# Scales looked at later, coefficients on SyncE's DMA queue, feed-forward pieces in column strips, alternating key tiles, residuals added on TensorE

### What is the reference?

```python
q_amp = softplus(x @ Wq_amp.T); q_phi = pi * tanh(x @ Wq_phi.T)          # keys the same
q_amp = q_amp / sqrt(mean(q_amp ** 2, per head) + 1e-6)
q_cos, q_sin = q_amp * cos(q_phi), q_amp * sin(q_phi)
scores = (q_cos . k_cos + q_sin . k_sin) / sqrt(8) * exp(score_log_scale)[head]
scores = where(causal, scores, -inf)
x = layernorm(x + softmax(scores) @ v @ Wo.T)
h = gelu(butterfly(x @ W_exp + b_exp, up_weights, 512) + up_bias)
y = butterfly(h, down_weights, 512) @ W_con + b_con + down_bias
x = layernorm(x + y)
```

### What was edited?

- The DVE's look at the scales moves from ahead of the first `bound` to behind `bound(2)`. PE takes phases(0) ahead of amplitudes(2) to (4); ACT takes tanh and sines unit by unit.
- The three loads of butterfly coefficients move from GpSimd's to SyncE's queue, ahead of the feed-forward and tail loads, which wait for them.
- The spreads come after slots 0, 1 and 7 instead of 3, 4 and 9; 20 matmuls on zeros run before the first scores; the feed-forward steps move to later slots.
- Key tiles are taken in the order of `KT_ORDER`; a query tile's sums are complete at `tile_ends`.
- The steps' matmuls and transposes are written as four matmuls of 32 output rows each (`by_strips`); a transpose becomes a matmul against the identity.
- Both residuals and the output biases are added in PSUM by matmuls; layernorm reads PSUM. `xq` is no longer loaded.
- hidden(0) moves from the step list to behind o_turn(1); `finish` has other numbers of matmuls on zeros.

```diff
 SOFTPLUS_IS_LINEAR = 20.0
+KT_ORDER = (0, 1, 2, 3, 4, 5, 6, 7, 8, 14, 9, 15, 10, 13, 12, 11)
 V_ORDER = (3, 0, 4, 1, 2)
-SPREAD_AT = ((("spread", 2), 3), (("spread", 3), 4), (("spread", 4), 9))
-
-STEPS = ((("up_lo", 0), 15), (("up_lo", 1), 16), (("up_mid", 0), 18), (("up_mid", 1), 19), (("up_turn",), 27), (("down_mid",), 32),
-         (("o_turn", 0), 33), (("down_lo",), 34), (("attn_turn", 0), 35), (("wo", 0), 36), (("x1_turn", 0), 39), (("hidden", 0), 44), (("o_turn", 1), 44))
+SPREAD_AT = ((("spread", 2), 0), (("spread", 3), 1), (("spread", 4), 7))
+
+STEPS = ((("up_lo", 0), 19), (("up_lo", 1), 20), (("up_mid", 0), 21), (("up_mid", 1), 22), (("up_turn",), 28), (("o_turn", 0), 32),
+         (("down_mid",), 34), (("attn_turn", 0), 35), (("wo", 0), 36), (("down_lo",), 37), (("x1_turn", 0), 40))
+WARM = 20
...
 def make_slots():
     slots = []
-    for kt in range(KT):
+    for kt in KT_ORDER:
...
-def layer(nc, xT, xq, w_in, wo, log_scale, log_scale_rows, lead, max_lead, up_x, down_x, lo_coef, mid_coef, hi_coef,
+def layer(nc, xT, w_in, wo, log_scale, log_scale_rows, lead, max_lead, up_x, down_x, lo_coef, mid_coef, hi_coef,
...
         first_slot.setdefault(sl.kt, sl.n)
-    begins = {first_slot[TILES[u][0]]: u for u in range(NU)}
-    second_half = first_slot[P // EDGE]
+    begins = {min(first_slot[kt] for kt in TILES[u]): u for u in range(NU)}
+    tile_ends = [max(sl.n for sl in slots if sl.kt < (t + 1) * P // EDGE) for t in range(QT)]
...
     spreads = [("spread", u) for u in range(2, NU)]
-    end_order = [("attn_turn", 1), ("wo", 1), ("y", 0), ("x1_turn", 1), ("y", 1)]
+    end_order = [("o_turn", 1), ("attn_turn", 1), ("wo", 1), ("y", 0), ("x1_turn", 1)]
...
         def mean_at(u):
...
+
+        def hidden_bank(t, b):
+            return ps_s[:, 0, b * P:(b + 1) * P] if t == 0 else ps_s[:, b, 0:P]
+
+        def y_bank(t):
+            return ps_m[:, misc["y", 0][0], :] if t == 0 else ps_o[:, 1, :]
...
         def head_rows(h):
...
             sp.dma_start(lead_sb[:, :], lead).then_inc(lead_loaded, 16)
-            sp.wait_ge(x_loaded[NU - 1], 16)
+            sp.dma_start(lo_sb[:, :, :, :, :], lo_coef).then_inc(coef_loaded, 16)
+            sp.dma_start(mid_sb[:, :, :, :, :], mid_coef).then_inc(coef_loaded, 16)
+            sp.dma_start(hi_sb[:, :, :, :, :], hi_coef).then_inc(coef_loaded, 16)
+            sp.wait_ge(coef_loaded, 16 * 3)
...
             sp.dma_start(up_feat[:, :, :], up_x).then_inc(ffn_loaded, 16)
-            sp.dma_start(xq_sb[:, :, :], xq.rearrange("(t p) d -> p t d", p=P)).then_inc(tail_loaded, 16)
...
             sp.dma_start(up_bias_sb[:, :], up_bias).then_inc(tail_loaded, 16)
-            for i in (0, 1):
-                sp.dma_start(out_bias_sb[:, i, :], out_biases[i:i + 1, :].broadcast_to([P, D])).then_inc(tail_loaded, 16)
+            sp.dma_start(out_bias_sb[:, :], out_biases).then_inc(tail_loaded, 16)
...
+            def by_strips(m, lhsT, rhs):
+
+                for c in range(STRIPS):
+                    rows = slice(32 * c, 32 * (c + 1))
+                    ins = pe.matmul(m[rows, :], lhsT[:, rows], rhs, start=True, stop=True)
+                return ins
...
             def mean_squares(u):
...
             def values_stand(u):
...
+
+            def residual(m, xt):
+
+                for c in range(STRIPS):
+                    rows = slice(32 * c, 32 * (c + 1))
+                    pe.matmul(m[rows, 0:D], xt[:, rows], ident[:, :], start=True, stop=False)
...
             def step(s):
...
                     for i in (0, 1):
-                        ins = pe.matmul(m[:, i * (D + 1):(i + 1) * (D + 1)], wide[:, 0, 2 * s[1] + i, :], up_feat[:, 2 * s[1] + i, :], start=True, stop=True)
+                        ins = by_strips(m[:, i * (D + 1):(i + 1) * (D + 1)], wide[:, 0, 2 * s[1] + i, :], up_feat[:, 2 * s[1] + i, :])
...
                     for b in range(HB):
-                        ins = pe.matmul(m[:, b * D:(b + 1) * D], wide[:, 1, b, :], down_feat[:, b, :], start=True, stop=True)
+                        ins = by_strips(m[:, b * D:(b + 1) * D], wide[:, 1, b, :], down_feat[:, b, :])
...
                 elif k == "up_turn":
...
                     for b in range(HB):
-                        ins = pe.transpose(m[:, b * P:(b + 1) * P], up_feat[:, b, 0:D], ident[:, :])
+                        ins = by_strips(m[:, b * P:(b + 1) * P], up_feat[:, b, 0:D], ident[:, :])
...
                 elif k == "o_turn":
...
                             pe.wait_ge(sums_taken, 2 + blk // 2)
-                        ins = pe.transpose(m[:, blk * P:(blk + 1) * P], o_sb[:, t, blk * P:(blk + 1) * P], ident[:, :])
+                        ins = by_strips(m[:, blk * P:(blk + 1) * P], o_sb[:, t, blk * P:(blk + 1) * P], ident[:, :])
...
                 elif k == "attn_turn":
                     taken(("o_turn", s[1]))
-                    full(s, pe.transpose(fill(s)[:, 0:P], attn[:, s[1], :], ident[:, :]))
+                    full(s, by_strips(fill(s)[:, 0:P], attn[:, s[1], :], ident[:, :]))
                 elif k == "wo":
+                    pe.wait_ge(tail_loaded, 16 * 3)
+                    q = slice(s[1] * P, (s[1] + 1) * P)
+                    m = fill(s)
+                    residual(m, xT_sb[:, q])
                     taken(("attn_turn", s[1]))
-                    pe.wait_ge(tail_loaded, 16 * 5)
-                    full(s, pe.matmul(fill(s)[:, 0:D], attnT[:, s[1] * P:(s[1] + 1) * P], wo_sb[:, :], start=True, stop=True))
+                    for c in range(STRIPS):
+                        rows = slice(32 * c, 32 * (c + 1))
+                        ins = pe.matmul(m[rows, 0:D], attnT[:, q][:, rows], wo_sb[:, :], start=False, stop=True)
+                    full(s, ins)
                 elif k == "x1_turn":
-                    pe.wait_ge(x1_ready, s[1] + 1)
-                    full(s, pe.transpose(fill(s)[:, 0:P], x1[:, s[1], :], ident[:, :]))
-                elif k == "hidden":
-                    taken(("up_turn",))
-                    taken(("x1_turn", s[1]))
-                    m = fill(s)
-                    for b in range(HB):
-                        ins = pe.matmul(m[:, b * P:(b + 1) * P], up_w[:, b * P:(b + 1) * P], x1T[:, s[1] * P:(s[1] + 1) * P], start=True, stop=True)
-                    full(s, ins)
+                    taken(("wo", s[1]))
+                    full(s, by_strips(fill(s)[:, 0:P], x1[:, s[1], :], ident[:, :]))
                 elif k == "y":
                     taken(("down_lo",))
-                    if s[1] == 0:
-                        taken(("hidden", 0))
-                    m = fill(s)
+                    taken(("x1_turn", s[1]))
+                    pe.wait_ge(tail_loaded, 16 * 3)
+                    pe.wait_ge(consts_ready, 2)
+                    m = fill(s) if s[1] == 0 else y_bank(1)
+                    pe.matmul(m[:, 0:D], bias_ones[:, :], out_bias_sb[:, :], start=True, stop=False)
+                    pe.matmul(m[:, 0:D], x1T[:, s[1] * P:(s[1] + 1) * P], ident[:, :], start=False, stop=False)
                     for b in range(HB):
-                        if s[1]:
-                            pe.wait_ge(hid_ready, b + 1)
-                        ins = pe.matmul(m[:, 0:D], hidT[:, s[1], b, :], down_feat[:, b, :], start=(b == 0), stop=(b == HB - 1))
-                    full(s, ins)
+                        pe.wait_ge(hid_ready, 1 + s[1] * (b + 1))
+                        ins = pe.matmul(m[:, 0:D], hidT[:, s[1], b, :], down_feat[:, b, :], start=False, stop=(b == HB - 1))
+                    ins.then_inc(y_made, 1)
...
             def scores(sl):
                 if sl.n == 0:
-                    pe.wait_ge(first_placed, 16 * 2 * len(PRODUCTS))
...
                     pe.wait_ge(normed, 1)
+                    keep_warm(ps_s[:, 0, :], WARM)
+                    pe.wait_ge(first_placed, 16 * 2 * len(PRODUCTS))
...
                                             prob[:, sl.n % NPROB, h % 2, col + lo - a:col + hi - a], start=False,
-                                            stop=(sl.kt == (t + 1) * P // EDGE - 1 and blk == H // GH - 1))
+                                            stop=(sl.n == tile_ends[t] and blk == H // GH - 1))
...
             def row_maxima():
...
             def finish():
-                keep_warm(ps_o[:, 0, :], 5)
+                step(("o_turn", 1))
+                taken(("up_turn",))
+                taken(("x1_turn", 0))
+                for b in range(HB):
+                    ins = pe.matmul(hidden_bank(0, b), up_w[:, b * P:(b + 1) * P], x1T[:, 0:P], start=True, stop=True)
+                ins.then_inc(hid_made, 1)
                 step(("attn_turn", 1))
-                keep_warm(ps_o[:, 0, :], 7)
...
                 step(("y", 0))
-                keep_warm(ps_o[:, 0, :], 14)
+                keep_warm(ps_o[:, 0, :], 10)
                 step(("x1_turn", 1))
-                keep_warm(ps_o[:, 0, :], 7)
+                keep_warm(ps_o[:, 0, :], 5)
...
                 for b in range(HB):
```

(94 more changed lines are left out.)

### What did one profiled run look like?

The page is one execution under the profiler, slowest core; times in us unless marked ns, Lnnn a source line. Parts: engine busy times, 40 slices in busy tenths (PEclk is TensorE's granted clock), DMA queues, the critical chain, the costliest instruction groups (busy, mean ns, idle before and its releaser), DMA issues.

```text
span 102.2 us, 3679 instructions; the slowest of 8 cores (97.5 to 102.2 us)
## 1 busy us (share of the span) xinstructions
PE 79.8 (78%) x1374; PEld 54.7 (54%) x1375; DVE 60.1 (59%) x132; ACT 56.3 (55%) x85; POOL 42.9 (42%) x93
## 2 busy tenths in 40 slices
PE   2998767969135899999984999999999819998400
PEld 1553433759022477676653654667767718697300
DVE  4683747699999039999803289986334203244510
ACT  0522549999919415969770399696757733102100
POOL 4994766978788888789600000000002000020220
PEclk9999999999955559999998599999999998599995
DMA  1974767002722710565723000000000000000010
GB/s 20 264 199 136 238 121 247 18 6 61 194 63 57 203 49 6 142 169 127 207 63 79 2 6 0 6 6 0 6 0 10 6 0 6 0 0 0 20 31 25
DMA packets 7591, 7.14 MB, mean 70 GB/s; under 512 B 1232, under 2 KB 6624, under 8 KB 7568
## 3 DMA queue, kind: packets, MB, share of 16 engines
q1 hardware_dynamic: 6752, 5.84, 22.1%
q0 software_dynamic: 240, 0.74, 2.0%
q10 hardware_dynamic: 576, 0.27, 1.1%
HBM read 3.17 MB, written 0.13 MB: 32 GB/s over the span
## 4 chain that ended last, share of the span: by engine, by line
PE 29%; issue 23%; DVE 14%; ACT 12%; DMA 9%; SPq 3%; ACTq 2%; POOL 2%; DVEq 1%; POOLq 1%
PE ps_o L506 9%; DMA scale_sb<-log_scale 7%; ACT prob L656 7%; PE ps_s L480 5%; PE ps_o L378 2%; DMA kq_words<-first_parts 2%; PE ps_m L414 2%; PE ps_m L403 2%; PE ps_m L372 2%; DVE parts L900 2%; POOL rstd L810 2%; ACT soft L621 2%; SPq L309 1%; DVE amp L839 1%; ACT L687 1%
## 5 line engine op out<-in xcount | busy, mean ns | idle before, releaser
L656 ACT ACTIVATE prob<-ps_s 128x960 f32<-128x960 f32 (+11 forms) x42 | 34.7, 860 | 18.2 <-PE ps_s L485 17.9
L506 PE MATMUL ps_o<-prob,v_ext 128*9 128x128 f32 (+7 forms) x768 | 24.3, 249 | 2.2 <-issue 2.2
L810 POOL TENSOR_TENSOR rstd<-lnv,minus_half 128x1 f32<-128x1 f32 x4 | 2.2, 555 | 45.2 <-DVE lnv L959 45.2
L480 PE MATMUL ps_s<-kq_words 64*128 64x256 f16 (+15 forms) x256 | 16.3, 235 | 5.2 <-DMA kq_words<-first_parts 3.9
L506 PEld LDWEIGHTS ps_o<-prob,v_ext 128*9 128x9 f32 x768 | 12.8, 91 | 7.1 <-issue 3.8
L480 PEld LDWEIGHTS ps_s<-kq_words 64*128 64x128 f16 x256 | 6.7, 96 | 13.0 <-issue 11.8
L485 PE MATMUL ps_s<-one_hot,mask_keys 64*128 64x32 bf16 (+5 forms) x84 | 8.5, 192 | 0.0
L353 PE MATMUL ps_s<-xT_sb,w_sb 128*128 128x512 f32 (+1 forms) x12 | 6.4, 665 | 0.8 <-DMA xT_sb<-xT 0.4
L378 PE MATMUL ps_o<-zeros 128*128 128x256 bf16 x33 | 5.6, 325 | 0.0
L900 DVE TENSOR_TENSOR parts<-rect,parts 128x512 f16<-128x512 f32 (+1 forms) x8 | 5.5, 726 | 0.0
L1044 DVE COPY up_feat<-ps_m 128x258 f32<-128x258 f32 x4 | 1.7, 426 | 6.4 <-issue 3.6
(11 more groups left out here) (141 smaller groups left out, 158.8 us busy)
## 6 DMA issues: line engine op xcount, KB each, us to landing
kq_words<-parts SPq DMA_DIRECT2D x18, 128.0 KB, 2.4
xT_sb<-xT SPq DMA_DIRECT2D x4, 256.0 KB, 5.7
kq_words<-first_parts SPq DMA_DIRECT2D x6, 128.0 KB, 2.5
lo_sb<-lo_coef POOLq DMA_DIRECT2D x1, 512.0 KB, 5.4
kq_words<-parts SPq DMA_DIRECT2D x6, 64.0 KB, 2.8
up_feat<-up_x SPq DMA_DIRECT2D x1, 258.0 KB, 3.1
w_sb<-w_in ACTq DMA_DIRECT2D x2, 128.0 KB, 4.4
down_feat<-down_x SPq DMA_DIRECT2D x1, 256.0 KB, 2.8
```

The costliest lines, as they stand in the source:

```text
L480: pe.matmul(ps_s[:, 2 * s + b, i * w:(i + 1) * w], kq[rows, sl.first + i, keys], kq[rows, sl.first + i, EDGE * kt:NQ], start=(i == 0), sto ...
L506: ins = pe.matmul(ps_o[32 * j:32 * j + VW, t, blk * P + lo - t * P:(blk + 1) * P], v_ext[:, sl.kt, h, :], prob[:, sl.n % NPROB, h % 2, col ...
L656: ins = act.activation(prob[:, sl.n % NPROB, :, 0:n], ps_s[:, 2 * s:2 * s + 2, 0:n], ACT.Exp, scale=DOWN)
L810: pool.tensor_tensor(rstd[:, t:t + 1], lnv[:, t:t + 1], minus_half[:, :], ALU.pow).then_inc(rstd_ready, 1)
```

### How fast was the old version?

| | |
|---|---|
| time, median of 3 runs | 103.86 us (103.06 to 105.22) |
| the profiled execution: its time, its span (core 0, the slowest) | 103.78 us, 102.2 us |
| spans of the eight cores | 97.5 to 102.2 us |
| busy PE, DVE, ACT, POOL | 79.8, 60.1, 56.3, 42.9 us |
| granted TensorE clock, mean of core 0, range of the cores | 0.904, 0.896 to 0.949 |
| the first two exps of soft done (ACT) | 7.59 and 8.84 us |
| scale_sb landed, read by DVE; first DVE work on soft | 9.44 us; 9.55 us |
| first scores on PE | 29.82 us |
| last product with the values on PE ends | 84.64 us |
| start of the last layernorm's last operation | 97.96 us |

### What was expected?

TensorE was taken to bound the kernel from first scores to last product with the values, then a serial chain over DVE, PE, ACT and POOL. Terms summed to 4.2 us, plus an estimated 1 us: 98.7 us, range 95.8 to 101.8.

### What happened to the run time?

Slower: a run takes 2.2% more time than it did.

| | before | changed |
|---|---|---|
| time, median of 10 runs each | 103.5 us (102.51 to 105.22) | 106.18 us (104.84 to 108.39) |
| ratio, 95% interval | | 1.0224 (1.0159 to 1.0288) |
| profiled execution: time, span of its slowest core | 103.78, 102.2 us (core 0) | 105.07, 103.5 us (core 4) |
| busy PE, DVE, ACT, POOL | 79.8, 60.1, 56.3, 42.9 us | 82.5, 59.6, 56.8, 41.1 us |
| matmuls recorded on TensorE | 1374 | 1621 |

A forecast was written before the change was run, and what follows sets the result against it.

The forecast's parts named there:

- The front starts 0.3 us earlier: Before the first scores: DVE's later look at the scales lets its work on soft start earlier, gaining 0.3 us.
- The first part of the slots gains 3.0 us: First slots: zero matmuls end the half clock of 30 to 38 us, earlier spreads remove DVE's 4.23 us wait; together 3.0 us.
- The middle gains 2.0 us: Middle slots: steps three slots later remove TensorE's 1.63 us wait for DVE and the clock dip after it; 2.0 us.
- Given back at o_turn(0), 2.0 us: Between last up_mid and first sums: some 11 us of DVE work against ten PE slots of about 0.9 us; loses 2.0 us.
- Transposes cost 0.5 us more: At o_turn(1) and o_turn(0): transposes written as float32 products take longer, costing 0.5 us.
- The end gains 1.4 us (0.9 + 0.8 - 0.3): End: wo no longer behind zero matmuls 0.9 us, two DVE additions gone 0.8, new zero matmuls ahead of x1_turn return 0.3.
- A stall without a releaser shrinks by 1 us: Last products: part of a further 2.19 us stall may go with the mixed widths, estimated 1 us.
- The rival way named in the prediction: DVE's late butterfly stages stall TensorE 5 us or more at o_turn(0), strips lengthen slots: 107 us; slower had chance 0.04.

### Why was the prediction wrong?

The prediction was 98.7 us with a range of 95.8 to 101.8 us; the changed kernel took 106.18 us (103.5 before), 2.2% longer by the ratio of 1.0224 (1.0159 to 1.0288).

**The main cause.** TensorE stands 3.0 to 3.44 us on every core at the transpose of the first query tile's sums, o_turn(0), because DVE is not through with its butterfly stages and has not copied the sums. Behind this wait the granted clock was 0.50 to 0.64 on the eight cores for 4 us. With that transpose moved four slots later, the five steps behind it three slots later and nothing else changed, the wait vanished, the clock stayed at 1.00 there and the kernel took 101.43 us instead of 106.18; DVE's last operation ended 3.0 us earlier in the median of the cores. A second cause is the writing of the feed-forward pieces and transposes in strips of 32 rows: with it undone alone, the kernel took 102.5 us (0.9995 of before). With both edits it took 99.63 us beside 103.90 for the kernel before.

**Step by step**, in medians over the cores, changed against before. The steps forecast at the front, in the middle, at o_turn(0) and at the end each came out 1.5 to 2.6 us worse than forecast; only the first part of the slots did better.

- *The front starts 0.3 us earlier.* Wrong in sign: the first scores came at 31.18 us instead of 29.95. DVE's first work on soft did start earlier (8.1 us instead of 9.8), but the first scores wait for the DMAs that place the first unit's parts. DVE finished these parts at 26.05 us instead of 25.72, and the last of them landed 4.6 us behind that instead of 3.6, at 30.63 us instead of 29.50. The 20 zero matmuls, some 2.2 us long, now follow directly on the last values and end after that landing; as the landing was only 0.15 to 0.77 us ahead of the first scores, they can have cost no more than this. With the orders of the front put back the landing took 3.8 us and the first scores came at 30.58 us; the kernel before with only zero matmuls and early spreads had 3.7 us and 29.96 us. Why the parts land later in the new order stays open. The change also sends the coefficient loads out at 4.7 us instead of 11.9 (slowest cores), and with them the scales landed at 10.0 us instead of 9.6.
- *The first part of the slots gains 3.0 us.* Right in mechanism, and more than forecast: from the first scores to tile 4 it took 15.7 us instead of 20.4. The clock from 30 to 38 us rose from 0.50 to 0.61 on the cores to 1.00 on all of them, and one up_lo piece of 0.7 us (a product of the up matrix) left this stretch for the next. The kernel before with only early spreads and zero matmuls had 3.2 us of the gain.
- *The middle gains 2.0 us.* It gained nothing. The wait at up_mid, the second product of the up matrix, did go (0.8 to 1.6 us on the cores), but from tile 4 to tile 8 it took 15.7 us instead of 15.1. The up_lo piece of 0.7 us is new in this stretch, up_turn in strips took 1.08 us instead of 0.66, and the slowest core stood 1.83 us without a releaser ahead of up_lo; on the other cores such stalls added up to 1.0 us or less.
- *Given back at o_turn(0), 2.0 us.* This is the step that failed: the mechanism was named, the size missed, 4.4 us lost between tile 8 and the last product with the values for the 2.0 forecast. I had set 11 us of DVE work against ten slots of 0.9 us on TensorE. DVE took 12.5 us from its last up_mid copy to the sums (11.4 before), since the copy of up_w now stands between the two pairs of stages and waits 1.46 us for up_turn. The copy itself comes on top, and the half clock was not in the sum: the slot behind the wait took 1.51 us on the slowest core where the same slot took 0.88 us before. The stretch grew from 17.5 to 21.9 us. With the feed-forward pieces put back to their earlier slots the kernel still took 105.19 us: DVE took the sums no earlier, because it then stood 2.2 to 3.5 us for up_turn. So it is not DVE's work alone that sets the time of the sums, but also the place of this copy; moving the copy back behind the down stages was not run.
- *Transposes cost 0.5 us more.* Too small: I counted two of them, but every one is in strips. Three four-block transposes at 1.08 instead of 0.66 us and four single ones at 0.43 instead of 0.30 us make 1.8 us of TensorE's time, not all of it waited for.
- *The end gains 1.4 us (0.9 + 0.8 - 0.3).* It gained nothing: 13.54 us from the last product to DVE's last operation, against 13.47. On the slowest cores the statistics of the second query tile's first layernorm did come 1.2 us earlier behind the last product with the values (4.36 against 5.57 us). It was lost again on TensorE's queue: y(0), the last product of the first query tile, and the ten zero matmuls held x1_turn(1), the transpose of the second tile's x1, and the two products that replaced the DVE additions now stand ahead of the last product. The kernel before (core 0), then the changed kernel (core 4):

```profile
93.36 1.07 PE L553 MATMUL ps_s<-x1T,up_w 128*128 128x128 f32 x8
94.37 1.23 PE L457 MATMUL ps_m<-down_feat,hidT 128*128 128x128 f32 x8
```

```profile
92.12 1.25 PE L394 MATMUL ps_o<-zeros 128*128 128x256 bf16 x10
93.31 0.43 PE L369 MATMUL ps_m<-ident,x 128*32 128x128 f32 x8
...
94.31 1.13 PE L581 MATMUL ps_s<-x1T,up_w 128*128 128x128 f32 x8
95.37 0.48 PE L476 MATMUL ps_o<-out_bias_sb,bias_ones 2*128 2x128 f32 x2
95.78 0.49 PE L477 MATMUL ps_o<-ident,x1T 128*128 128x128 f32 x2
96.11 1.06 PE L480 MATMUL ps_o<-down_feat,hidT 128*128 128x128 f32 x8
```

  x1 was ready at 92.58 us and its transpose began at 93.31. The bias and the residual took 0.74 us (95.37 to 96.11) between the hidden layer and the last product, which began 1.80 us behind the hidden layer's start where it began 1.01 us behind before: work taken off DVE's chain was put on TensorE's, which is the same chain.
- *A stall without a releaser shrinks by 1 us.* The one of 2.19 us became several, 1.83, 0.68 and 0.73 us on the slowest core, where it did not shrink at all; over the cores such stalls from tile 4 on fell from 2.2 to 1.9 us in the median.

The rival way named in the prediction, DVE's late stages stalling TensorE and the strips lengthening the slots, at 107 us, is what happened, with a wait of 3.4 us instead of 5. Slower had been given a chance of 0.04, too little for a wait whose two sides were known only to a microsecond each.

**The shapes of the pieces.** The Trainium skill, "TensorE: Matmul & The Clock Gate", section "Part 3: Packing small matmuls — row/col tiling", describes packing for products with fewer than 128 output rows or contraction rows, which leave most of the array idle. The pieces here fill 128 output rows, and the trace agrees that there is little to win: a four-block down product took 1.16 us whole and 1.05 to 1.09 us in strips. The same page of the Trainium skill, section "Part 4: PE-mode transpose", describes a transpose as a matmul in a mode of its own with the data and an identity as operands; here that form is one record for each block (4 in 0.60 to 0.68 us), and the plain float32 product with the identity, in strips, is 32 records in 1.08 us.

### What carries over to other kernels?

When a step of one engine waits for a long serial chain of another, move the step behind work that does not need it: four slots later was worth 3.0 us here. Add up the time that the chain really needs, the waits inside it too, against the slots that are left. Giving the chain its first inputs earlier brought nothing here, as it then stood for a later one. Charge the slower clock behind a wait of several microseconds. Work moved from DVE to TensorE gained here only where it was issued before the wait that it should shorten; the residual of wo was, the residual and bias of the last product were queued behind the hidden layer.

### What did the runs show of the hardware?

- In the changed kernel, after TensorE waits of 3.0 to 3.44 us, the clock was 0.50 to 0.64 in the next 4 us on all eight cores, and on the slowest a slot took 1.51 us instead of 0.88. Waits at the same place of 2.1 to 2.7 us, with the feed-forward pieces earlier or the strips undone, were followed by 0.50 to 0.69 on thirteen of sixteen cores and by 1.00 on three. Where o_turn(0) was moved, the cores' mean clocks were 0.950 to 0.980, against 0.911 to 0.962 in the changed kernel.
- DVE stands 3.0 to 3.7 us between its last split and its first copy on the cores of the kernel before (medians 50.58 to 54.12 us), and again where the splits ended earlier (46.81 to 50.33 us). The profile names no releaser (3.57 us on core 0 before). In program order the branch on the flag stands there, and on every core of both kernels a load of 8 KB of instructions starts 0.7 to 1.8 us into it. That points to code loading; no run tried it.
- TensorE has such stalls too, up to 2.3 us each, in stretches of many small matmuls. They moved with every reordering: 2.19 us ahead of the end before, 1.83 us at tile 5 after. What they are is not shown.
- Three coefficient loads put early on SyncE's queue came with a later landing of the scales, which ScalarE's queue loads: 10.7 us instead of 9.6 where the orders of the front were as before. That one caused the other is likely, not shown.
